# Four graph layers on one core: GpSimd's program in the edge passes unrolled, its index copies dropped, and a new order of work on every engine

## The diff under test

It acts on the five edge passes alone. GpSimd's loop over turns is written out, one turn after the other, with every index a constant. The index copies and their semaphores go: each indirect DMA takes its column of offsets straight from the large table (`src_cols`, `src_table_cols`, `dst_gather_cols`, `out_index`). In pass "0" the map gathers write straight into `map_cols`, and a copy and a semaphore go with it. The scatter of pass "3" becomes four steps with places of their own in the order. The wait for a finished scatter moves from GpSimd's `index` step to DVE's `x4`. All five rows of `PLAN` for the edge passes are new, and so is the order on every engine there; the row of the node pass stays. The loops of the other engines stay, but in pass "3" DVE's begins one turn later.

```diff
-        "3": (13.60, (3.109, 1.240, 1.578, 3.389, 0.333, 4.415, 11.511, 3.343, 12.513, 12.886, 13.462, 13.467,
-        13.472, 13.477, 12.361, 12.366, 13.482, 13.487, 15.591, 14.277, 14.628, 14.633, 14.821, 24.517, 18.525,
-        14.826, 19.229, 25.877, 27.989, 36.243, 28.304, 32.344, 10.156, 30.639, 33.886, 33.891, 36.932), ()),
...
+        "3": (22.967, (1.832, 11.271, 11.271, 2.938, 11.938, 15.777, 19.971, 21.707, 28.170, 27.522, 28.216, 28.262,
+        32.602, 34.361, 28.355, 37.014, 39.351, 39.914, 40.582, 43.941, 46.186, 47.286, 50.554,
+        43.711, 52.420, 51.487, 58.408, 51.545, 53.294, 54.870, 64.192, 25.274, 26.266, 26.266,
+        26.266, 29.907, 30.222, 30.222, 34.020), ()),
...
-        "3": [("PE", "y3")] + slot_norm("sq5", "x4", False) + [("POOL", "scatter")]}[layer]
-    side = [("POOL", "index")] + [("POOL", f"gather{t}") for t in range(TILES)]
+        "3": [("PE", "y3")] + slot_norm("sq5", "x4", False) + [("POOL", f"scatter{t}") for t in range(TILES)]}[layer]
+    side = [("POOL", f"gather{t}") for t in range(TILES)]
...
-                if step == "index":
-                    pool.tensor_copy(index[u][:, :], cols[:, ds(tile_index, TILES)]).then_inc(index_ready[u], 1)
-                    pool.wait_ge(index_ready[u], 1)
-                    pool.sem_clear(index_ready[u])
...
-                if step == "keep_map":
-                    pool.wait_ge(map_ready[u], (i + 1) * 16 * TILES)
-                    pool.tensor_copy(c.map_cols[:, ds(i * ITER_TILES + u * TILES, TILES), :], map_rows[u][:, :, :])\
-                        .then_inc(map_kept[u], 1)
...
+            def column(cols, u, i, t):
+                tile = i * ITER_TILES + u * TILES + t
+                return at_index(cols[:, tile:tile + 1], 0)
+
+            def gather_source(u, i, t):
+                if layer == "0":
+                    pool.indirect_dma_start(c.map_cols[:, i * ITER_TILES + u * TILES + t, :], None, dram.slot_map,
+                                            column(c.src_cols, u, i, t)).then_inc(map_ready, 16)
+                else:
+                    pool.indirect_dma_start(src_rows[u][:, t, 0:src_width], None, table, column(c.src_table_cols[order], u, i, t))\
+                        .then_inc(src_ready[u], 16)
...
+            def work(u, i, step):
+                kind, t = step[:-1], int(step[-1])
+                if kind == "gather" and layer == "0":
+                    gather_source(u, i, t)
+                elif kind == "gather" and exists(u, i + 1):
+                    if t == 0:
+                        pool.wait_ge(*g.PE.done(u, i, "srcT"))
+                    gather_source(u, i + 1, t)
+                elif kind == "dst_gather" and exists(u, i + 1):
+                    if t == 0:
+                        pool.wait_ge(*g.PE.done(u, i, "dstT"))
+                    gather_target(u, i + 1, t)
+                elif kind == "scatter":
+                    if t == 0:
+                        pool.wait_ge(*g.DVE.done(u, i, "x4"))
+                    pool.indirect_dma_start(a["out"], column(c.out_index, u, i, t), new[u][:, t, :], None,
+                                            bounds_check=N - 1, oob_is_err=False).then_inc(stored[u], 16)
...
-            every_turn(pool, run, FULL_ITERS - 1)
+            for i in range(SLOT_ITERS + 1):
+                for u, turn, step in turns(g, "POOL", i, "in" if i == 0 else "out" if i == SLOT_ITERS else "all"):
+                    work(u, turn, step)
...
+                    if step == "x4" and not (isinstance(i, int) and i == 0):
+                        v.wait_ge(stored[u], i * 16 * TILES)
...
-            every_turn(v, run, FULL_ITERS)
+            every_turn(v, run, FULL_ITERS, 2 if layer == "3" else 1)
```

More of the change, by code:

```diff
@@ L157, in turns, with every_turn @@
                 yield u, (i - 1 if late else i), step
-def every_turn(engine, run, peeled):
+def every_turn(engine, run, peeled, first=1):
     run(0, "in")
-    with engine.Fori(1, peeled) as i:
+    for i in range(1, first):
+        run(i, "all")
+    with engine.Fori(first, peeled) as i:
         run(i, "all")
@@ L173, in plan @@
         steps.names = [step for of, step in chain if of == engine and not step.startswith(UNCOUNTED)]
-UNCOUNTED = ("store", "index", "gather", "put", "dst_index", "dst_gather", "keep_map", "scatter")
+UNCOUNTED = ("store", "gather", "put", "dst_gather", "scatter")
 def tiles_of(t):
@@ L1013, in slot_chain @@
               slot_norm("sq4", "x3", scaled_by="ACT") + [("ACT", "store")],
-        "3": [("PE", "y3")] + slot_norm("sq5", "x4", False) + [("POOL", "scatter")]}[layer]
-    side = [("POOL", "index")] + [("POOL", f"gather{t}") for t in range(TILES)]
+        "3": [("PE", "y3")] + slot_norm("sq5", "x4", False) + [("POOL", f"scatter{t}") for t in range(TILES)]}[layer]
+    side = [("POOL", f"gather{t}") for t in range(TILES)]
     if layer == "0":
-        side += [("POOL", "dst_index")] + [("POOL", f"dst_gather{t}") for t in range(TILES)] + [("POOL", "keep_map")]
+        side += [("POOL", f"dst_gather{t}") for t in range(TILES)]
     return head + front + softmax + sums + mean + back + side
@@ L1053, in slot_pass @@
         g.z = logit_rows
-        index, side_index = g.many("index", [P, TILES], I32), g.many("side_index", [P, TILES], I32)
-        map_rows = g.many("map_rows", [P, TILES, 2], I32)
         src_ready, dst_ready, keep_ready = g.sems("src_ready"), g.sems("dst_ready"), g.sems("keep_ready")
@@ L1059, in slot_pass @@
         stored = g.sems("stored")
-        index_ready, side_index_ready = g.sems("index_ready"), g.sems("side_index_ready")
-        map_ready, map_kept, cleared = g.sems("map_ready"), g.sems("map_kept"), g.sem("cleared")
+        map_ready, cleared = g.sem("map_ready"), g.sem("cleared")
         x2_rows = g.many("x2_rows", [P, TILES, D]) if layer == "2b" else None
@@ L1151, in gather_target @@
-            def gather_target(u, t):
-                pool.indirect_dma_start(dst_rows[u][:, t, :], None, a["x"], at_index(side_index[u][:, t:t + 1], 0))\
-                    .then_inc(dst_ready[u], 16)
[L1155 to L1172, removed]
-            if layer == "0":
[L1175 to L1188, removed]
-                    pool.wait_ge(cleared, STREAMS)
-                for u in g.streams:
-                    pool.tensor_copy(index[u][:, :], c.src_table_cols[order][:, u * TILES:(u + 1) * TILES])\
-                        .then_inc(index_ready[u], 1)
-                for u in g.streams:
-                    pool.wait_ge(index_ready[u], 1)
-                    pool.sem_clear(index_ready[u])
-                    for t in range(TILES):
-                        gather(u, t)
@@ new lines, in gather_target @@
+            def gather_target(u, i, t):
+                pool.indirect_dma_start(dst_rows[u][:, t, :], None, a["x"], column(c.dst_gather_cols, u, i, t))\
+                    .then_inc(dst_ready[u], 16)
+            def work(u, i, step):
[15 more added lines that the diff above has]
+                                            bounds_check=N - 1, oob_is_err=False).then_inc(stored[u], 16)
@@ new lines, in _ @@
+            if layer == "2b":
+                for u in g.streams:
+                    pool.memset(src_rows[u][:, :, src_width:], 0.0).then_inc(cleared, 1)
+                pool.wait_ge(cleared, STREAMS)
+            for u in g.streams:
+                for t in range(TILES):
+                    (gather_target if layer == "0" else gather_source)(u, 0, t)
+            for i in range(SLOT_ITERS + 1):
+                for u, turn, step in turns(g, "POOL", i, "in" if i == 0 else "out" if i == SLOT_ITERS else "all"):
+                    work(u, turn, step)
@@ L1199, in _ @@
+            if layer == "0":
+                pool.wait_ge(map_ready, SLOT_TILES * 16)
             if layer == "3":
```

## What the kernel has to compute

```python
x = _layernorm(x + _L0_gnn_ref(x, edge_attr_64, edge_index, ...))   # 16 heads, q.k * tanh(edge)
x = _layernorm(x + _L1_gnn_ref(x, edge_index, ...))                 # GAT with self loops, 4 heads, gelu
x = _layernorm(x + _L2_gnn_ref(x, edge_index, ...))                 # two GATv2 layers, elu
x = _layernorm(x + _L3_gnn_ref(x, edge_index, edge_attr_64, ...))   # GAT with edge features
...
# the part that all four share (from _L3_gnn_ref):
h = (node_features @ W_node.T).reshape(num_nodes, H, HD)
h_src = h[src]; h_tgt = h[tgt]
att = jnp.sum(jnp.concatenate([h_src, h_tgt, e], axis=-1) * a, axis=-1)
m = jnp.maximum(jax.ops.segment_max(att, tgt, num_segments=num_nodes), 0.0)
ex = jnp.exp(att - m[tgt])
denom = jax.ops.segment_sum(ex, tgt, num_segments=num_nodes) + (num_edges - deg)[:, None] * jnp.exp(-m)
h_prime = jax.ops.segment_sum((ex / denom[tgt])[:, :, None] * h_src, tgt, num_segments=num_nodes)
```

## The kernel as it stood

| | |
|---|---|
| time, median of 3 | 4524.6 us |
| time of the profiled execution (its span) | 4555.5 us |
| PE, DVE, ACT, POOL busy, share of the span | 82%, 78%, 71%, 54% |
| preparation and node pass | 0 to 1387 us |
| pass "0" | 1387 to 2080 us |
| pass "1" (ACT busy for 550.5 us, PE 537.9, DVE 530.7, POOL 224.9) | 2083 to 2724 us |
| pass "2a" | 2724 to 3311 us |
| pass "2b" (DVE busy for 489.8 us, PE 386.0, POOL 252.0) | 3311 to 3838 us |
| pass "3" | 3838 to 4555 us |

### One profiled run, no edit

How to read it: one execution, slowest core, us unless ns; L and a number is a source line. 1 busy time by engine, 2 the same in 40 slices (tenths; PEclk the granted TensorE clock), 3 DMA queues, 4 the chain that set the end, 5 groups by cost and what they waited for, 6 DMA issues and landing times. The chain is left out here.

```text
span 4555.5 us, 74285 instructions
## 1 busy us (share of the span) xinstructions
PE 3736.2 (82%) x19896; PEld 2525.2 (55%) x20115; DVE 3567.4 (78%) x5989; ACT 3254.0 (71%) x10835; POOL 2447.4 (54%) x2740
## 2 busy tenths in 40 slices
PE   3999999999986999996888868888867776777675
PEld 2777777777763666664555544555434443444444
DVE  3777777777775878885888868999979996667776
ACT  2999999999994888884999974555557775333333
POOL 3666666666646777753343314333155552667775
PEclk9999999999997999998999989999989998888888
DMA  2455544554543333322333323333234443222321
GB/s 52 126 133 135 132 128 133 134 132 127 134 117 96 87 93 85 92 67 74 85 89 85 86 57 93 106 107 107 75 103 117 122 117 93 76 79 80 85 81 44
DMA packets 690753, 451.53 MB, mean 99 GB/s; under 512 B 138595, under 2 KB 618185, under 8 KB 690624
## 3 DMA queue, kind: packets, MB, share of 16 engines
q1 hardware_dynamic: 504736, 310.80, 25.2%
q0 software_dynamic: 56528, 81.64, 7.2%
q10 hardware_dynamic: 129360, 57.82, 4.6%
HBM read 252.90 MB, written 199.90 MB: 99 GB/s over the span
## 5 line engine op out<-in xcount | busy, mean ns | idle before, releaser
L224 ACT ACTIVATE node_z<-psum 128x128 f32<-128x128 f32 x1960 | 508.8, 287 | 30.4 <-PE psum L204 29.1
L1162 POOL DMA_INDIRECT slot_src_rows<-x,slot_index x392 | 425.4, 1085 | 172.7 <-issue 109.9
L609 ACT ACT_TABLE_LOAD x397 | 509.4, 1283 | 7.6 <-ACT slot_new L1279 0.4
L224 ACT ACTIVATION_READ_ACCUMULATOR node_z<-psum 128x1 f32 x1960 | 430.5, 220 | 0.0
L224 ACT ACTIVATE slot_logit<-psum 128x128 f32<-128x128 f32 x980 | 256.4, 280 | 174.3 <-PE psum L204 170.1
L204 PE MATMUL psum<-center,slot_t 128*128 128x128 f32 x1176 | 216.3, 287 | 92.6 <-ACT slot_t L218 50.0
L850 DVE TENSOR_TENSOR node_x<-psum,node_rstd 128x512 f32<-128x512 f32 x294 | 200.9, 683 | 111.6 <-POOL node_rstd L945 109.8
L1553 DVE TENSOR_TENSOR_SCAN slot_den<-slot_expo,slot_den 128x512 f32<-128x512 f32 x147 | 188.2, 1280 | 116.0 <-ACT slot_expo L218 91.3
L942 POOL TENSOR_TENSOR node_variance<-node_mean_square,eps 128x4 f32<-128x4 f32 x196 | 80.5, 411 | 362.3 <-ACT node_z L224 355.8
L1162 POOL DMA_INDIRECT slot2b_src_rows<-xl,slot2b_index x196 | 225.4, 1150 | 83.5 <-issue 48.9
L1148 POOL DMA_INDIRECT out_nodes<-slot_new,slot_side_index x196 | 219.8, 1121 | 91.7 <-POOL slot_side_index L1142 43.9
(11 more groups left out here) (400 smaller groups left out, 12659.0 us busy)
## 6 DMA issues: line engine op xcount, KB each, us to landing
x<-node_x SPq DMA_DIRECT2D x294, 256.0 KB, 3.0
slot_keep<-keep SPq DMA_DIRECT2D x147, 256.0 KB
node_xT<-in_x_T SPq DMA_DIRECT2D x98, 256.0 KB
out_nodes<-node_x SPq DMA_DIRECT2D x98, 256.0 KB
x<-slot_new ACTq DMA_DIRECT2D x98, 256.0 KB
slot_dst_rows<-x SPq DMA_DIRECT2D x98, 256.0 KB
staged<-node_gathered SPq DMA_DIRECT2D x98, 128.0 KB, 2.5
xl<-node_xl SPq DMA_DIRECT2D x98, 128.0 KB, 3.4
```

Of the source, the lines that this page charges most:

```text
L224: ins = act.activation(g.z[u][:, t, :], rows[:, t, :], ACT.Square, scale=float(D ** -0.5), accum_out=g.mean_square[u][:, t:t + 1])
L609: act.add_instruction(mybir.InstLoadActFuncSet(name=nc.get_next_instruction_name(), ins=[], outs=[], act_func_set_id=wanted[0]))
L1162: pool.indirect_dma_start(src_rows[u][:, t, 0:src_width], None, table, at_index(index[u][:, t:t + 1], 0))\
```

## A guess before measuring

The prediction took GpSimd to bound the last pass and nearly fill the first edge pass, but not the three between. Gains of 100 + 45 + 20 + 10 = 175 us take 4524.6 to about 4350 us, range 4270 to 4435.

## On the chip

New time over old: 0.9541, so faster.

The kernel after the change takes 4317.2 us (median of 4 runs, 4312.2 to 4319.4), the kernel before in the same comparison 4522.7 us: a ratio of 0.9541, 95% interval 0.9528 to 0.9554, so 205 us less.

The account below looks back on a forecast made before the run.

Parts of the forecast that it names:

- The sum of 175 us: Whole kernel: gains of 100 + 45 + 20 + 10 us over the edge passes, so 4524.6 becomes about 4350 us.
- Last pass, said to fall by 100 us: Pass "3": GpSimd sets the pace at 14 us a chunk; without copies about 12, so 717 us becomes about 615.
- First edge pass, said to fall by 45 us: Pass "0": GpSimd falls to about 11.5 us a chunk, PE takes over at 13.2, a gain of 45 us.
- Second edge pass, said to fall by 20 us: Pass "1": not limited by GpSimd; only the new orders can help, by 20 us.
- The passes "2a" and "2b", said to give 5 us each: Passes "2a" and "2b": not limited by GpSimd; only the new orders can help, by 5 us each.
- The way to a slower end: Passes 1, 2a, 2b: operations ahead of work their input waits for, 1.5 us a chunk, about 4570 us; chance of slower 0.04.

## Looking back

### Why the prediction was right

The time fell by 205 us (4522.7 to 4317.2), inside the range that was given (4270 to 4435 us) and 33 us below the point of 4350. The sum of 175 us was made of five terms, and the passes show each.

The main cause is that two limits were lifted together. In the last pass the order of work on the other engines took 13.6 us a chunk by itself, since DVE stood idle for 2.6 us before `agg` and 1.2 us before `den` (the scan that sums the exponentials) in every chunk. GpSimd's program, with its copies, their waits and eight issues, came close behind: 13.1 us a chunk, measured with the new orders. With both lifted, GpSimd's eight bare issues are what is left: 11.3 us a chunk, and the pass went from 711 to 588 us. That the issues are the limit is shown by a kernel that leaves out one of the eight: the pass fell to 537 us, and DVE became the limit at 10 us a chunk.

**Last pass, said to fall by 100 us: it fell by 123.** The list of what is left was right, eight issues at 1.1 plus 0.3 us. Sized too high was the period after, about 12 us a chunk where 11.3 came. The prediction said that GpSimd sets the pace of this pass, with its removed copies as the source of the gain and the new order as the filler of DVE's waits. Both are needed, but the first statement was wrong: before the change the order set the pace. GpSimd's new program with the old orders measured 711 us in this pass, no gain at all. The new orders with GpSimd's old program measured 680 us. The reading behind it was that GpSimd's busy and idle time fill the window, which they do for any engine. GpSimd did have hardly a wait for others, and DVE with 284.6 busy us of 400 looked free. But DVE's 110 us of waits came from its own order (`rec`, then a round trip over ACT and PE, then `agg`) and not from GpSimd: with GpSimd relieved and the order kept they were still 109 us. That could have been read before, since no engine's wait in that stretch was for a transfer of GpSimd. The forecast held all the same, because the sum was worked out from the state after the change (eight issues here, PE's busy time in the first edge pass), and the change lifts both limits at once.

**First edge pass, said to fall by 45 us: it fell by 44.** PE took over as forecast; in the steady stretch it is busy for 394 of 400 us. Here too neither half alone gave anything: GpSimd's new program with the old orders took 686 us, the old program with the new orders 680, against 682 before. The size was right, and the cause as given (GpSimd's copies) was half of it.

**Second edge pass, said to fall by 20 us: it fell by 36**, and all of it is the order's: with the new orders and GpSimd's old program it already took 602 us. This term was a guess without a row for its size. A row was there: ACT was busy for 369 of 400 us in the steady stretch before and for 389 after, which is the room that an order could use.

**The passes "2a" and "2b", said to give 5 us each: 4 and 0, both within the scatter of a pass between two profiles.** DVE was busy for 400 of 400 us in the steady stretch of "2a" before and after, and for 399 in "2b". The order of an engine that is never idle has nothing to give.

**The way to a slower end** that was named, steps placed ahead of work that their input waits for, didn't come with the planned orders, but it is real. In the last pass, with GpSimd's new program and the old order, one step of DVE (`agg`) moved by hand made it 836 us instead of 711, and ten steps moved on four engines 803 us. Which places of the planned order avoid this stays open.

**The clock moved with it.** The granted TensorE clock in the steady stretch of the last pass was 0.88 of full speed with the old order, 0.95 after the change, 1.00 with one issue a chunk left out, and 0.80 in the hand-made order of ten moves. In the kernel with `agg` and the squares moved, the engine stood idle for 3.6 us before `y3`. Then a pair of 128-column matmuls took 0.63 to 0.64 us, and 0.39 us at the end of the same group. The pairs started 0.42 to 0.43 us apart at first; in the same group of the ten-move kernel they started 0.22 to 0.23 us apart further on. So a stall of PE cost more than its own length, about 0.2 us for each pair at the slower level. How much of the 205 us the clock gave back no run separates. Both levels, 1.2 and 2.4 GHz, are in the Trainium skill, "TensorE: Matmul & The Clock Gate", section "What's actually happening"; the trace agrees, with starts that lie twice as far apart.

**What GpSimd's row shows.** After the change a map gather of 8 bytes a row took 1037 ns in the mean, gathers of 512 bytes a row 1018 to 1179 ns, depending on the pass, and the gather of 256 bytes a row of pass "2b" 1414 ns, for a cause that is open. The Trainium skill ("Perfetto Trace Analysis", section "DMA Instruction — SWDGE (GPSIMD)") says that the profiler's end of such an instruction is the end of making the descriptors, not of moving the data. The trace agrees: the time does not follow the bytes, and the rows gathered in the edge passes land 2.6 to 3.4 us after the issue in the median, where the instruction takes 1.0 to 1.4 us.

### What to carry to other kernels

Before crediting an engine with the pace of a stretch, ask of each wait of the other engines whether it would go if that engine were faster. A wait for an answer to the engine's own last step won't, and if nobody waits for the engine in question, relieving it gives nothing. When two limits lie close together, try the halves of a change both alone and together: here one alone gave 0 us in the last pass, the other 31, both 123. In a program where each engine works through a fixed queue, look at what a moved operation feeds and at what stands behind its consumers on their engines: here one step moved by itself took the pass from 711 to 836 us.

### What the runs showed of the hardware that was not expected

- The loop on GpSimd cost nothing that the timed runs show: with the new orders, 4452 us with the loop and 4450 us written out. A 4-column index copy of 0.2 to 0.35 us cost 0.8 to 0.9 us more in waiting for its own semaphore.
- A column of offsets that lies in a table of 196 columns cost about as much as one from a tile of 4: with the new orders the gather took 1085 ns from the table and 1159 ns from the tile, the scatter 1124 and 1093 ns.
- GpSimd did a 128x512 float32 multiply-and-add with constants in 618 ns, and an addition of two such tiles in 1649 ns, where DVE takes 682 ns. Beside the addition, DVE's subtraction of two SBUF tiles went from 676 to 946 ns in the mean. The Trainium skill ("SBUF — State Buffer", section "Who interferes with whom") says that a DVE instruction with two SBUF inputs contends with a GpSimd instruction that reads SBUF. The slower subtraction agrees with it; no run here separates the operations that overlap from those that don't.
